# Selective scan and FFN on eight cores: constant diagonals from the weight ring, dt's row spread by DMA, x loaded in pieces

**Profiler page.** One profiled execution on the slowest core, in us unless ns is written; L12 is line 12 of the kernel. 1 busy time (PEld: TensorE's weight loads), 2 busy tenths in 40 slices (PEclk: granted clock), 3 DMA queues, 4 the chain that ended last, 5 costly groups with the idle time before them and its releaser, 6 DMA issues.

```text
span 3694.6 us, 72468 instructions; the slowest of 8 cores (3669.5 to 3694.6 us)
## 1 busy us (share of the span) xinstructions
PE 3157.1 (85%) x21816; PEld 2078.2 (56%) x21816; DVE 3080.5 (83%) x2688; ACT 2808.6 (76%) x4264; POOL 1103.5 (30%) x1541
## 2 busy tenths in 40 slices
PE   6766678988889889899889898899889897887897
PEld 2333345655656656666566565566566665555676
DVE  1999978978989889898889889998899999898700
ACT  5777668786888958978788878989688886878422
POOL 6222324122521234221441224322342214311222
PEclk9888889999999999999999999999999999999999
DMA  7478886445534454345444454444444444443576
GB/s 127 69 101 112 126 163 137 130 119 148 146 119 138 121 151 147 115 125 160 141 130 136 132 151 137 119 135 132 158 142 128 133 137 132 120 121 110 146 238 193
DMA packets 266006, 500.76 MB, mean 136 GB/s; under 512 B 27536, under 2 KB 60688, under 8 KB 263440
## 3 DMA queue, kind: packets, MB, share of 16 engines
q1 hardware_dynamic: 234272, 407.95, 37.8%
q0 software_dynamic: 14464, 71.26, 12.9%
q10 hardware_dynamic: 16896, 16.91, 1.3%
HBM read 533.59 MB, written 55.18 MB: 159 GB/s over the span
## 4 chain that ended last, share of the span: by engine, by line
PE 43%; ACT 18%; DVE 18%; issue 15%; DMA 3%; POOL 2%; DVEq 1%; ACTq 0%; SPq 0%; POOLq 0%
DVE hq L985 12%; PE ps_f L687 7%; PE ps_f L651 7%; ACT da L830 7%; PE ps_dbx L501 6%; PE ps_f L529 6%; PE ps_y L517 6%; DVE hm L995 5%; ACT L830 3%; ACT hh L890 2%; PE ps_f L593 2%; DMA wr<-w_scr 2%; PE ps_f L540 2%; ACT L890 1%; PE ps_f L674 1%
## 5 line engine op out<-in xcount | busy, mean ns | idle before, releaser
L985 DVE TENSOR_TENSOR_SCAN hq<-da,state,ps_dbx 128x512 bf16<-128x512 f16 x1536 | 1855.8, 1260 | 272.3 <-PE ps_dbx L501 244.9
L830 ACT ACTIVATE da<-delta,prm_sb 128x512 f16<-128x512 f32 x2048 | 1339.9, 713 | 48.4 <-DVE hq L985 35.7
L501 PE MATMUL ps_dbx<-dp,vt 128*128 128x256 bf16 x4096 | 641.2, 281 | 238.0 <-DVE hq L985 234.4
L985 DVE TENSOR_TENSOR_SCAN hq<-da,ps_dbx 128x512 bf16<-128x512 f16 x512 | 585.9, 1199 | 134.2 <-PE ps_dbx L501 133.4
L995 DVE TENSOR_TENSOR hm<-hq,crep 128x2048 bf16<-128x2048 bf16 x512 | 645.3, 1260 | 0.2 <-DVE hq L985 0.2
L501 PEld LDWEIGHTS ps_dbx<-dp,vt 128*128 128x128 bf16 x4096 | 380.1, 100 | 469.7 <-issue 378.6
L1118 POOL CAST state<-hq 128x4 f32<-128x4 bf16 x384 | 71.7, 187 | 1744.2 <-DVE hm L995 1744.2
L517 PE MATMUL ps_y<-hm,cst_sb 128*128 128x512 bf16 x2048 | 560.0, 398 | 3.9 <-DVE hm L995 3.9
L651 PE MATMUL ps_f<-y,wr 128*128 128x256 bf16 x4096 | 494.6, 275 | 64.7 <-ACT hh L890 24.8
L529 PE MATMUL ps_f<-xT,wr 128*128 128x512 bf16 x2048 | 508.0, 393 | 33.2 <-DMA wr<-wts 16.3
L687 PE MATMUL ps_f<-hh,wr 128*128 128x256 bf16 x4096 | 487.4, 273 | 14.1 <-DMA wr<-w_scr 13.5
(11 more groups left out here) (90 smaller groups left out, 2771.9 us busy)
## 6 DMA issues: line engine op xcount, KB each, us to landing
wr<-w_scr SPq DMA_DIRECT2D x1499, 256.0 KB, 3.0
w_scr<-wts POOLq DMA_DIRECT2D x28, 1024.0 KB, 13.1
crep<-c_scr POOLq DMA_DIRECT2D x32, 512.0 KB, 4.4
outT<-rr ACTq DMA_DIRECT2D x16, 1024.0 KB, 5.7
wr<-wts POOLq DMA_DIRECT2D x53, 256.0 KB, 5.9
xt_scr<-xt POOLq DMA_DIRECT2D x8, 1024.0 KB, 12.4
wr<-xt_scr SPq DMA_DIRECT2D x64, 128.0 KB, 3.4
xT<-xt_scr SPq DMA_DIRECT2D x6, 1024.0 KB, 8.0
```

What stands on the lines that cost most here:

```text
L501: i = t.matmul(ps_dbx[s % 2][:, tb * 256:(tb + 1) * 256], vt[g % 2][:, tb * P:(tb + 1) * P], dp[:, k * 1024 + tb * 256:k * 1024 + (tb + 1) ...
L830: s_.activation(da[:, (e % NDA) * T:(e % NDA + 1) * T], delta[g % 2][:], AF.Exp, scale=a_col(dt, 2 * k + n)).then_inc(s_da, 1)
L985: v.tensor_tensor_scan(hq[:, at:at + T], da[:, (e % NDA) * T:(e % NDA + 1) * T], ps_dbx[s % 2][:, n:2 * T:2], first, OP.mult, OP.add).then ...
```

**Old kernel.**

| | before |
|---|---|
| time, median of 3 | 3690.67 us (lowest 3689.65) |
| the profiled execution: its time | 3696.17 us |
| its span, slowest core | 3694.6 us |
| spans of the 8 cores | 3669.5 to 3694.6 us |
| PE (TensorE matmul) busy | 3157.1 us, 85% |
| DVE (VectorE) busy | 3080.5 us, 83% |
| ACT (ScalarE) busy | 2808.6 us, 76% |
| POOL (GpSimd) busy | 1103.5 us, 30% |
| granted TensorE clock, that core | 0.951 |

**Task.**

```python
xz = jnp.einsum('bld,ed->ble', x, W_in)
xc, z = jnp.split(xz, 2, axis=-1)
xc = silu(causal_depthwise_conv4(xc, conv_w) + conv_b)
xp = jnp.einsum('bld,ed->ble', xc, W_x)              # 33 rows: B (16), C (16), dt (1)
delta = jax.nn.softplus(xp[..., -1:] * w_dt + b_dt)
dA = jnp.exp(delta[..., None] * -jnp.exp(A_log))
dBx = (delta * xc)[..., None] * B_in[:, :, None, :]
h = dA_t * h + dBx_t;  y_t = sum_n h * C_t           # scan over time
y = (ys + D_param * xc) * silu(z)
x = layernorm(x + y @ W_out.T)
h = gelu(x @ W1.T + scale * lora1(x) + b1)
x = layernorm(x + h @ W2.T + scale * lora2(h) + b2)
```

**Modification.** Three things. First, for chunks 2 to 7 the four tap diagonals of the convolution come as a ring tile (128 KB), and for all tiles from the 17th on the D diagonal does (32 KB); before, GpSimd built each. Second, dt's row becomes a 33rd output row of the matmuls for B and C; it is copied to SBUF, written to DRAM and read back to all 128 partitions, and the 16 matmuls for it go. Third, x of a chunk is loaded in eight DMAs of 128 KB between weight tiles and not in one of 1 MB. One of the 11 buffers of `da` goes as well, and the three steps for B, C and dt move one or two slots.

```diff
-NDA = 11
+NDA = 10
@@ plan
-            pool[s1].append(("CD", c, j))
+            if c < 2:
+                pool[s1].append(("CD", c, j))
-        pe[b14 + 3].append(("PR1", c))
-        act[b14 + 4].append(("PR1", c))
-        pe[b14 + 4].append(("PR2", c))
-        act[b14 + 5].append(("PR2", c))
-        act[b14 + 6].append(("BNC", c))
-        pe[b14 + 6].append(("PR3", c))
-        act[b14 + 7].append(("PR3", c))
+        pe[b14 + 2].append(("PR2", c))
+        act[b14 + 3] += [("PR2", c), ("BNC", c)]
+        pe[b14 + 4].append(("PR3", c))
+        act[b14 + 5].append(("PR3", c))
+        act[b14 + 6].append(("DTREP", c))
-        pool[g * NP + 2].append(("DD", g))
+        if g < NDT:
+            pool[g * NP + 2].append(("DD", g))
+        else:
+            pe[g * NP + 6].insert(0, ("DD", g))
@@ tiles_of
-    if it[0] == "PR1":
-        return [(T_DT, False), (T_DT + 1, True)]
+    if it[0] == "X2" and it[1] >= 2:
+        return [(("CD", it[2]), True)]
+    if it[0] == "DD":
+        return [(("DD", it[1] % NDT), False)]
@@ sync_program
             if c >= 2:
-                x_after.setdefault(w_at[("Z", (c - 1) * NDT - 1)] + NW, []).append(c)
+                for k in range(NKD):
+                    at = min(w_at[("Z", (c - 1) * NDT - 1)] + NW + k, w_at[("X1", c, 0)])
+                    x_after.setdefault(at, []).append((c, k))
-            sy.dma_start(out=xT[c % 2][:], in_=xt_scr[c]).then_inc(s_xld[c % 2], 16)
+            sy.dma_start(out=xT[c % 2][:, k * T:(k + 1) * T],
+                         in_=xt_scr[c][:, k * T:(k + 1) * T]).then_inc(s_xld[c % 2], 16)
+            if tile in cd_tiles or tile in dd_tiles:
+                src, at, n = (T_CD + tile[1] // 2, tile[1] % 2 * 512, 512) if tile in cd_tiles else \
+                    (T_DD + tile[1] // 8, tile[1] % 8 * P, P)
...
+                sy.dma_start(out=to[:, 0:n], in_=w_scr[src][:, at:at + n]).then_inc(s_wld[i % NW], 16)
@@ sum_states
-                t.wait_ge(s_dd, g + 1)
-                t.matmul(ps_y[:], ddiag[g % 2][:], xc_tile(g), start=True, stop=False)
+                if g < NDT:
+                    t.wait_ge(s_dd, g + 1)
+                    t.matmul(ps_y[:], ddiag[g % 2][:], xc_tile(g), start=True, stop=False)
+                else:
+                    t.matmul(ps_y[:], weights(("DD", g), 0)[:, 0:P], xc_tile(g),
+                             start=True, stop=False).then_inc(s_wused, 1)
@@ bc_rows (dt_rows, with its 16 matmuls, is gone)
-                i = t.matmul(ps[0:32, :], cst[:, K_WX + k * 32:K_WX + (k + 1) * 32],
+                i = t.matmul(ps[0:33, :], cst[:, K_WX + k * 33:K_WX + (k + 1) * 33],
@@ bc_copy, c_store, new dt_spread
+            s_.copy(dtrow, ps[32:33, :]).then_inc(s_dtrow, 1)
             s_.copy(bc[:], ps[0:32, :]).then_inc(free(it), 1)
...
+            s_.wait_ge(s_dtrow, c + 1)
+            s_.dma_start(out=dt_scr[c % 2:c % 2 + 1], in_=dtrow).then_inc(s_dtscr, 16)
+        def dt_spread(c):
+            s_.wait_ge(s_dtscr, 16 * (c + 1))
+            if c > 0:
+                s_.wait_ge(s_edt, c * NDT)
+            s_.dma_start(out=dtrep[:], in_=dt_scr[c % 2].unsqueeze(0).broadcast_to([P, T])
+                         ).then_inc(s_dtrep, 16)
```

More of the change, by code:

```diff
@@ L31 @@
 N_SETUP = 5
-T_X, T_Z, T_WO, T_W1, T_W2, T_DT, N_TILES = 0, 16, 32, 48, 80, 112, 114
+T_X, T_Z, T_WO, T_W1, T_W2, T_CD, T_DD, N_TILES = 0, 16, 32, 48, 80, 112, 120, 122
 NW = 8
@@ L45 @@
     0, 256, 272, 288, 304, 384, 416, 417, 418, 422, 426
-K_ID, K_ONE, K_SEL, K_WX, N_CST = 0, 128, 256, 320, 832
+K_ID, K_ONE, K_SEL, K_WX, N_CST = 0, 128, 256, 320, 848
 def x_slots(c, j):
@@ L187, in place_casts @@
     pool[-40].append(("XFIRST", 1))
-    groups = [T_WO, T_WO + 4, T_X, T_Z, T_WO + 8, T_WO + 12, T_X + 4, T_Z + 4]
-    groups += [T_W1 + 4 * k for k in range(8)] + [T_X + 8, T_Z + 8, T_X + 12, T_Z + 12]
-    groups += [T_W2 + 4 * k for k in range(8)] + [T_DT]
+    groups = [T_WO, T_WO + 4, T_X, T_Z, T_CD, T_DD, T_WO + 8, T_WO + 12, T_X + 4, T_Z + 4]
+    groups += [T_W1 + 4 * k for k in range(8)] + [T_X + 8, T_Z + 8, T_X + 12, T_Z + 12, T_CD + 4]
+    groups += [T_W2 + 4 * k for k in range(8)]
     pool[2 * NP + 4].append(("XCAST", 0))
@@ L193, in place_casts @@
     for k, tile in enumerate(groups):
-        pool[3 * NP + 5 * k].append(("CAST", tile, 2 if tile == T_DT else 4))
+        pool[3 * NP + 5 * k].append(("CAST", tile, 2 if tile == T_DD else 4))
     for c in range(2, NC):
@@ L225, in banks @@
         for it in pe[s]:
+            if it[0] == "DD":
+                continue
             keys = [bank_key(it)]
@@ L287, in build_nc @@
     w_scr = nc.dram_tensor("w_scr", [N_TILES, P, 1024], BF16, kind="Internal").ap()
+    dt_scr = nc.dram_tensor("dt_scr", [2, T], F32, kind="Internal").ap()
     c_scr = nc.dram_tensor("c_scr", [2, NST, T], BF16, kind="Internal").ap()
@@ L320, in build_nc @@
     s_bnc = nc.alloc_semaphore("s_bnc")
+    s_dtrow = nc.alloc_semaphore("s_dtrow")
+    s_dtscr = nc.alloc_semaphore("s_dtscr")
+    s_dtrep = nc.alloc_semaphore("s_dtrep")
     s_edt = nc.alloc_semaphore("s_edt")
@@ L397, in build_nc @@
     msk1 = nc.alloc_sbuf_tensor("msk1", [16, 4], F32)
-    ut = nc.alloc_sbuf_tensor("ut", [16, TH], F32)
+    rows = nc.alloc_sbuf_tensor("rows", [64, T], F32)
     su = nc.alloc_sbuf_tensor("su", [16, 4 * TH], BF16)
@@ L407, in build_nc @@
     ps_f = [nc.alloc_psum_tensor(f"ps_f{j}", [P, 512], F32) for j in range(3)]
+    ut = rows[0:16, 0:TH]
+    dtrow = rows[32:33, :]
     ident = cst[:, K_ID:K_ID + P]
@@ L427, in sync_program @@
         cast_seen = set()
+        cd_tiles = [("CD", j) for j in range(NDT)]
+        dd_tiles = [("DD", j) for j in range(NDT)]
         x_after = {}
@@ L430, in sync_program, with x_load @@
             if c >= 2:
-                x_after.setdefault(w_at[("Z", (c - 1) * NDT - 1)] + NW, []).append(c)
[L433 to L438, removed]
-            sy.dma_start(out=xT[c % 2][:], in_=xt_scr[c]).then_inc(s_xld[c % 2], 16)
+                for k in range(NKD):
+                    at = min(w_at[("Z", (c - 1) * NDT - 1)] + NW + k, w_at[("X1", c, 0)])
+                    x_after.setdefault(at, []).append((c, k))
+        def x_load(c, k):
+            if k == 0:
+                sy.wait_ge(s_cast[("XCAST", c)], 16)
+                j, n = bank_of[("Z", (c - 1) * NDT - 1)]
+                sy.wait_ge(s_full[j], n + 1)
+            sy.dma_start(out=xT[c % 2][:, k * T:(k + 1) * T],
+                         in_=xt_scr[c][:, k * T:(k + 1) * T]).then_inc(s_xld[c % 2], 16)
         for i, tile in enumerate(w_order):
@@ L443, in sync_program @@
                 continue
-            for c in x_after.get(i, ()):
-                x_load(c)
+            for c, k in x_after.get(i, ()):
+                x_load(c, k)
             if i >= NW:
@@ L452, in sync_program @@
             to = wr[:, (i % NW) * 1024:(i % NW + 1) * 1024]
-            if isinstance(tile, tuple):
+            if tile in cd_tiles or tile in dd_tiles:
+                src, at, n = (T_CD + tile[1] // 2, tile[1] % 2 * 512, 512) if tile in cd_tiles else \
+                    (T_DD + tile[1] // 8, tile[1] % 8 * P, P)
+                group = src - src % 4
+                if group not in cast_seen:
+                    cast_seen.add(group)
+                    sy.wait_ge(s_cast[("CAST", group)], 16)
+                sy.dma_start(out=to[:, 0:n], in_=w_scr[src][:, at:at + n]).then_inc(s_wld[i % NW], 16)
+            elif isinstance(tile, tuple):
                 _, c, h, u = tile
@@ L460, in sync_program @@
             else:
-                group = tile - tile % 4 if tile < T_DT else T_DT
+                group = tile - tile % 4
                 if group not in cast_seen:
@@ L524, in in_proj @@
             else:
-                t.wait_ge(s_xld[c % 2], 16 * (c // 2))
+                t.wait_ge(s_xld[c % 2], 16 * NKD * (c // 2))
             w = weights(it, 0)
@@ L536, in conv @@
             ps = bank(it)
-            t.wait_ge(s_cd, n + 1)
+            if c < 2:
+                t.wait_ge(s_cd, n + 1)
+                diag = cdiag[n % 2]
+            else:
+                diag = weights(it, 0)
             t.wait_ge(s_halo, n + 1)
             for k in range(4):
-                i = t.matmul(ps[:], cdiag[n % 2][:, k * P:(k + 1) * P], xpre[n % 2][:, 1 + k:1 + k + T],
+                i = t.matmul(ps[:], diag[:, k * P:(k + 1) * P], xpre[n % 2][:, 1 + k:1 + k + T],
                              start=(k == 0), stop=(k == 3))
[L542 to L554, removed]
             i.then_inc(full(it), 1)
@@ L559, in bc_rows @@
             ps = bank(it)
+            t.wait_ge(*emptied(("X2", c, NDT - 1)))
             for k in range(NDT):
-                i = t.matmul(ps[0:32, :], cst[:, K_WX + k * 32:K_WX + (k + 1) * 32],
+                i = t.matmul(ps[0:33, :], cst[:, K_WX + k * 33:K_WX + (k + 1) * 33],
                              xc_tile(c * NDT + k), start=(k == 0), stop=(k == NDT - 1))
@@ L721, in tensor_program @@
```

(28 more changed lines are left out.)

**Outcome.** Run time went down by 0.72%.

The changed kernel took 3667.33 us (median of 5, lowest 3662.61), beside 3694.33 us for the kernel before in the same series. The ratio is 0.9928 with a 95% interval of 0.9906 to 0.9951. That is 0.7% faster, or 27 us (18 to 35 us).

What follows compares the result with a forecast made beforehand. No single engine was taken to set the pace: the in-order TensorE stream and VectorE scan take turns. Terms: 28 (dt) + 9 (x) + 16 (halo) - 10 (costs) = 43 us off 3690.67, so 3648 us, range 3605 to 3692.

Steps and rivals of the forecast that it cites:

- The dt term: Dt's row on TensorE: its 16 matmuls stand in the chain of waits for 3.45 us, eight chunks, 28 us saved.
- The x term: End of a chunk: TensorE waits 2.23 us for a weight tile behind DMA; loading x in eight pieces saves 5 to 13 us.
- The halo term: Convolution waiting for GpSimd's halo copy: removing the 1.04 us diagonal build saves at most 33 us, half counted, 16 us.
- The costs: Small ring tiles shortening the ring's reach, one decay buffer fewer, DRAM round trip for dt's row: 10 us charged together.
- The warned-of way to a slower end: Weight ring: TensorE waits 0.5 us for each of 208 small tiles, losing 104 us, ending at 3742 us; held unlikely.

Runs made afterwards that it cites:

- the short build: Kernel before, with GpSimd building only 8 of 128 columns of each tap diagonal from chunk 2 on (convolution values wrong): 3679.89 us, ratio 0.9963.

**Why the prediction was right, and where its sum was wrong.**

The forecast was 3648 us with a range of 3605 to 3692 us, and a little over 1% faster; measured were 3667.33 us and 0.7%. The direction and the range held. Its sum was 28 us for dt's matmuls, 9 us for x in pieces, 16 us for the halo and 10 us of costs, 43 us in all against 27 us measured (22 us by the average over the cores of all executions). That the time fell inside the range owes something to the range, which is 87 us wide, twice the forecast gain. Of the three terms one was right, one was mis-sized, and one had nothing behind it.

**The main cause** of the gain is time taken out ahead of the TensorE work on which the scan waits, at three of the sixteen tiles into which the work of a chunk is cut. In the first and the fourth tile it is GpSimd's build of the tap diagonals, 1.04 us each, ahead of the copy of the halo (the three tokens before the chunk) for which the convolution's matmuls wait. Shortening the build to 0.24 us, and nothing else, made the places where it stands 0.79 and 0.81 us shorter. In the 15th it is the 16 matmuls for dt's row. With them gone, doing the 16 matmuls for B, C and dt twice, as much TensorE time as had been removed, made that tile 3.5 us longer (27.2 to 30.7 us), and the scan's wait grew from 3.21 to 6.66 us. The three tiles hold 23.9 of the 24.3 us that the five middle chunks gained; 4.7 us of these come with no part alone, as told below.

**The dt term was mis-sized, and it is the step that failed.** It took the removed 3.45 us times eight chunks, 28 us, all of it on the path. With dt's part alone the kernel gained 9.7 us as an average over cores and executions (slowest core: ratio 0.9956, 0.9915 to 0.9996), and the 15th tile of the middle chunks 1.7 us each. Three things were left out of the term. First, the matmuls for a chunk stand in the 15th tile of the chunk before it, and those for the first chunk before any scan, so only seven 15th tiles could profit, and the one of chunk 0 did not (24.2 us before, 24.6 us without them). Second, the new place of the remaining block is worse for the scan: with as many matmuls as before, but all in the one, earlier slot, the tile took 30.7 us and not 28.9 us. Whether the bunching or the earlier slot does this was not separated. Third, before the first scan the row now goes through DRAM, and from the matmuls to the first delta it takes 13.12 us instead of 9.95 us; with this part alone the start got 2.3 us longer, with the whole change 3.2 us longer.

**The x term (9 us) had the wrong cause.** A weight tile that took 11.77 us to come, and a wait of TensorE of 2.23 us for it, were put down to the 1 MB load of x. The load was issued 0.37 us before that wait ended (1741.51 and 1741.88); what was issued as the slow tile began was a cast of x on GpSimd's queue. With x in eight pieces alone, the ratio was 0.9987 (0.9928 to 1.0047) and the five middle chunks gained 1.0 us. That the cast slows the tile is read from the times of the two only; no run took the cast away, and eight weight tiles were on their way in the same 14 us. The waits that the term was to remove did go, but with dt's part: all waits of the down projection for weights were 13.5 us before, 8.9 us with x in pieces alone, and none with dt's part alone, in which two weight tiles a chunk are not loaded any more.

**The halo term (16 us) was right in kind and nearly in size.** It was to be half of 32 waits of 1.04 us. With the diagonals alone the kernel gained 18 us as an average over cores and executions, and the five middle chunks 13.4 us, 11.1 us of it in the two tiles where the halo was late. With the rest of the change on top (dt's row, x in pieces) the first tile gave 4.7 us more in these five chunks, which no part gave alone and no term of the sum foresaw. About 3.0 us of them are TensorE's clock: 12 matmuls behind the halo took 4.14 us at a mean granted clock of 0.64 with the diagonals alone, and 3.54 us at 0.78 with the whole change. What raises the clock there, and where the other 1.7 us come from, stays open.

**The costs (10 us) came out near 8 us, but elsewhere.** The small tiles added to the weight ring cost nothing that the runs show, and the lost `da` buffer little or nothing: putting it back cut ScalarE's wait from 124.4 to 41.6 us, and the middle chunks stayed within 0.5 us. Lost were 3.2 us at the start, 1.1 us in chunk 0, and 3.4 us in chunk 7 and the tail. The last figure appears only with the parts together (3.2 us also with the lost `da` buffer put back, at most 0.1 us with any part alone), and its cause stays open.

**Chunk 1 looks better than it is.** The trace of the kernel before has it 10.4 us longer than the one after. But every kernel with a single part has it shorter as well, by 5.7 us even with x alone, which gains nothing as a whole. The traced execution of the kernel before was 6.0 us longer, as a mean of its cores, than 17 others of the same kernel (3681.4 and 3675.4 us). So some 6 us of the 10.4 us are that execution's and not the change's, which leaves about 4 us. The 24.3 us of the middle chunks don't hang on it.

The warned-of way to a slower end, TensorE waiting 0.5 us for each of 208 small tiles, did not come: the down projection's waits for weights even fell from 13.5 to 1.2 us, those of the output projection rose from 4.1 to 9.6 us.

**What to carry to other kernels.**

In a pipeline of several in-order engines, size a removal tile by tile: find the slots in which the critical engine is starved, and count only what stands between its last work and the one that it waits for. There a microsecond of GpSimd work was worth as much as a microsecond of TensorE, while the 124 us of new waiting on ScalarE, which ran ahead, cost nothing. And before a wait is put down to a transfer, compare the times of issue: a load issued after the wait began is not its cause. Last, hold the trace that differences are taken from against the spans of other executions of the same kernel: here it was 6 us too long, a quarter of the gain.

**What was not expected of the hardware.**

- With the diagonals alone, TensorE's clock fell to its lower level (0.50 from 1353.8) right after a wait of 2.02 us. It stayed there through a second wait of 0.91 us, and 12 matmuls of 512 columns then took 5.3 us (1355.38 to 1360.66). In the kernel after, with waits of 2.02 and 1.19 us at the same place, the granted clock was 1.00. So the length of the waits just before does not settle which level is granted. In the kernel after, six cores took 3.48 us for that slot of chunk 3 and two took 4.73 us; on these two, 8 of the matmuls took 3.58 us, which is the lower level. The Trainium skill, "TensorE: Matmul & The Clock Gate", section "What's actually happening", has those two levels as set by recent activity; the trace agrees on the levels (0.50 and 1.00).
- Some places repeat closely from chunk to chunk and core to core: the third slot of the fourth tile took 4.00 to 4.27 us in all 40 of its cases (five chunks, eight cores) with the short build, and 4.79 to 5.64 us before. That is why a build 0.80 us shorter could be seen as 0.81 us in a span of 3690 us, while the time of the whole needed an interval of some 10 us either way. Others do not: the third slot of the first tile took 4.00 to 7.04 us before, and only its mean over the 40 cases can be read.
